# Gate stage of a graph-network kernel: where the broadcast numbers are loaded and the one-hots are made

## What was changed

VectorE makes the one-hots of round n+1 as the last part of `experts(n)`, ahead of `largest` and `sums`. ScalarE issues the load of the numbers of round i+1 ahead of its thirteenth Gelu of round i, not ahead of its first. What is computed is the same.

```diff
@@ experts(n, u), VectorE
                     if x == 0:
                         v.wait_ge(masked, n + 1)
                     choose(n, u, x)
+                if not (isinstance(n, int) and n == K - 1):
+                    make_hot(n + 1)
@@ three(i), VectorE
                         sums(k - 1, u - 1, i)
                     elif not (isinstance(k, int) and k == 0):
                         sums(k - 1, R - 1, i - 1)
-                    make_hot(k + 1)
@@ body(i, attend_before), ScalarE
             def body(i, attend_before):
-                if not (isinstance(i, int) and i == K - 1):
-                    load_near(i + 1)
                 for f in range(NX * FB):
                     if f == 2 * FB:
                         attend_before()
+                    if f == 3 * FB and not (isinstance(i, int) and i == K - 1):
+                        load_near(i + 1)
                     act.wait_ge(up[f], i + 1)
```

## The program it belongs to

```python
a_src = (h * att_src).sum(-1); a_dst = (h * att_dst).sum(-1)
e = leaky_relu(a_src[src] + a_dst[dst], negative_slope=0.2)
e_max = segment_max(e, dst)
ee = exp(e - e_max[dst])
denom = segment_sum(ee, dst)
agg = segment_sum(h[src] * (ee / denom[dst])[:, :, None], dst) + b_gat
scores = layernorm(agg).mean(heads); w = softmax of the top 2 of 4
for ei in range(4):
    hh = gelu(x @ W1[ei] + b1[ei])
    out = out + g[..., None] * (hh @ W2[ei] + b2[ei])
```

## The kernel as it stood

| quantity | value |
| --- | --- |
| time, median of 3 | 5050.0 us (5043.19 to 5057.21) |
| profiled execution | 5053.43 us, span 5051.3 us |
| TensorE busy | 3627.6 us (72%) |
| VectorE busy | 3758.0 us (74%) |
| ScalarE busy | 2383.0 us (47%) |
| GpSimd busy | 3062.9 us (61%) |
| mean granted TensorE clock | 0.871 of full speed |

### One profiled run, no edit

The page is one execution under the profiler, slowest core; times in us unless marked ns, Lnnn a source line. Parts: engine busy times, 40 slices in busy tenths (PEclk is TensorE's granted clock), DMA queues, the critical chain, the costliest instruction groups (busy, mean ns, idle before and its releaser), DMA issues. The chain is left out here.

```text
span 5051.3 us, 83193 instructions
## 1 busy us (share of the span) xinstructions
PE 3627.6 (72%) x20824; PEld 2711.7 (54%) x20825; DVE 3758.0 (74%) x8726; ACT 2383.0 (47%) x8940; POOL 3062.9 (61%) x2824
## 2 busy tenths in 40 slices
PE   5662588888888888888888887436787788788740
PEld 2331366666666656666666665225666666566630
DVE  9995799998998999899989897584444444444538
ACT  3431267776776676677766677173221221121200
POOL 0000677777777777777777775364765666566540
PEclk8775799999999999999999999756888888888865
DMA  4434566666666666666666664483221212112155
GB/s 151 146 119 68 137 170 170 171 167 165 172 169 170 164 172 166 164 169 172 168 169 166 172 173 120 95 232 86 41 42 41 44 38 45 43 38 46 40 158 177
DMA packets 572557, 646.40 MB, mean 128 GB/s; under 512 B 175066, under 2 KB 493456, under 8 KB 572305
## 3 DMA queue, kind: packets, MB, share of 16 engines
q1 hardware_dynamic: 413537, 351.18, 25.3%
q0 software_dynamic: 117824, 249.17, 21.7%
q10 hardware_dynamic: 40944, 43.80, 2.7%
HBM read 490.56 MB, written 153.25 MB: 127 GB/s over the span
## 5 line engine op out<-in xcount | busy, mean ns | idle before, releaser
L1172 POOL DMA_INDIRECT gnn_row<-xlx,gnn_rec x1764 | 2027.6, 1149 | 641.0 <-issue 551.7
L1329 ACT ACTIVATE gnn_row<-gnn_row 128x64 f32<-128x64 f32 x7056 | 1732.2, 340 | 0.0
L2078 POOL DMA_INDIRECT gate_tg<-tab,gate_idx x875 | 836.1, 955 | 474.5 <-issue 260.2
L1234 PE MATMUL gnn_pa<-gnn_row,gnn_hot 128*128 128x281 f32 x3528 | 985.7, 424 | 57.7 <-ACT gnn_row L1329 47.3
L1234 PEld LDWEIGHTS gnn_pa<-gnn_row,gnn_hot 128*128 128x128 f32 x3528 | 669.7, 200 | 232.8 <-ACT gnn_row L1329 67.1
L1215 PE MATMUL gnn_pz<-xr_ab,gnn_hot_t 128*128 x3528 | 688.2, 277 | 0.0
L2223 ACT ACTIVATE gate_hid<-gate_pU,gate_b 128x256 f32<-128x256 f32 x400 | 182.0, 474 | 1064.4 <-DVE gate_hot L1949 633.2
L2142 PE MATMUL gate_pU<-xr_ab,gate_w 128*128 x1600 | 408.8, 414 | 288.6 <-ACT gate_hid L2223 272.5
L903 DVE TENSOR_REDUCE gnn_lg<-gnn_z 128x8 f32<-128x512 f32 x882 | 592.7, 672 | 2.3
L1213 PE MATMUL gnn_pz<-gnn_we,gnn_stk 128*128 128x256 bf16 x1764 | 483.3, 274 | 77.3 <-DMA gnn_stk<-stack 77.3
L2142 PEld LDWEIGHTS gate_pU<-xr_ab,gate_w 128*128 128x128 f32 x1600 | 329.9, 211 | 350.0 <-ACT gate_hid L2223 281.7
(11 more groups left out here) (414 smaller groups left out, 5186.6 us busy)
## 6 DMA issues: line engine op xcount, KB each, us to landing
acc<-gnn_cur SPq DMA_DIRECT2D x441, 140.5 KB
gnn_low<-g_low SPq DMA_DIRECT2D x441, 128.0 KB
gnn_stk<-stack SPq DMA_DIRECT2D x441, 96.0 KB
gnn_row<-xlx,gnn_rec POOLq DMA_INDIRECT x1764
z<-gate_z ACTq DMA_DIRECT2D x100, 256.0 KB, 2.2
mix_z<-z SPq DMA_DIRECT2D x100, 256.0 KB, 6.0
stack<-front_cut SPq DMA_DIRECT2D x25, 768.0 KB, 4.7
gnn_rec<-in_rec SPq DMA_DIRECT2D x441, 34.0 KB
```

Source lines behind the costliest of these rows:

```text
L1172: pool.indirect_dma_start(out=row[:, S * par + G * j + t, 0:WL], out_offset=None, in_=xlx_d, in_offset=bass.IndirectOffsetOnAxis(ap=rec[:, ...
L1234: last = nc.tensor.matmul(pa[g][:, 0:RW], hot[:, g, t, :], row[:, S * par + G * j + t, :], start=(t == 0), stop=(t == G - 1))
L1329: last = nc.scalar.activation(row[:, at, cols], row[:, at, cols], ACT.Copy, scale=row[:, at, D + h:D + h + 1])
L2078: pool.indirect_dma_start(out=tg[:, u, w * TW:(w + 1) * TW], out_offset=None, in_=tab_d, in_offset=bass.IndirectOffsetOnAxis(ap=idx[:, u, ...
```

## A guess before measuring

It took a loop of waits to bound the kernel before, and GpSimd's 43.9 us a round after: 24 rounds at 10.5 us less, 252 us, minus about 30 us, gave 5050 - 222, about 4828 us, range 4790 to 4895 us.

## Timing with the edit

The edit saved 4.5% of the run time.

The changed kernel takes 4817.24 us (4813.53 to 4829.67), beside 5046.59 us of the kernel before in the same runs. The ratio is 0.9549, with a 95% interval of 0.9523 to 0.9575: 229 us less. The forecast was 4828 us.

The account below looks back on a forecast made before the run.

Parts of the forecast that it names:

- the Gelus waited for the sums: Gate stage: ScalarE's Gelus wait 27.9 us a round for VectorE's maxima, sums and one-hots; the change cuts this wait.
- GpSimd's gathers as the new limit: Gate stage: after the change GpSimd, with its issue gaps, sets the round at 43.9 us.
- TensorE's 40.4 us: Gate stage: TensorE's products for four experts, 10.1 us each, need 40.4 us a round.
- some 3 us a round: Gate stage after the change: TensorE's wait for GpSimd, through VectorE, some 3 us.
- The size of the new round: Gate stage: GpSimd's time with issue gaps over 25 rounds, 43.9 us a round, against 54.4 us before.
- 30 us for a fuller VectorE, for restarts and for the end of the stage: Allowance of about 30 us taken off the 252 us saving of the gate stage's 24 rounds.
- the forecast 222 us: Saving forecast for the whole kernel, taken from 5050 us to give about 4828 us.
- The way to the other side: Gate stage: TensorE's clock at only 0.7 makes 40.4 us 57.7 us, kernel about 5130 us; chance of slower 0.02.

## Afterwards

### Why the prediction was right, and where a term was off

**What was cut.** The prediction said that the Gelus waited for the sums, and TensorE and GpSimd through them. That is the main cause of the result. Before the change, ScalarE sat 633.2 us in 23 waits for the one-hots, which VectorE made behind its maxima and sums, and TensorE sat 272.5 us in 23 waits for the Gelus, about 12 us a round. After it both waits are zero. With only the one-hots moved the kernel took 4818.16 us, with only the load moved 4863.81 us, beside 5049.36 us before and 4817.24 us with both: each half cuts the loop, the halves don't add up, and the load in the Gelus adds nothing measurable to the early one-hots. Without the early one-hots the wait moves from the Gelus to TensorE's first one-hot product, where 10 us of other products hide most of it, and 4.2 us are left.

**What took over.** The prediction gave GpSimd's gathers as the new limit, ahead of TensorE's 40.4 us. This was shown: with 33 gathers a chunk in place of 35 the changed kernel took 4752.91 us, 64 us less; with 30 it took 4735.50 us, TensorE being the limit by then. In the kernel before, 30 gathers changed nothing (ratio 1.0009, 0.9995 to 1.0024). TensorE was said to wait some 3 us a round behind them; it waits 64.7 / 25 = 2.6 us.

**The size of the new round.** This is the term that was off. It was worked out as (836.1 + 260.2) / 25 = 43.9 us from the gathers of the kernel before, 955 ns each, and the issue gaps between them. They took 990 ns, so that the round of gathers is (866.5 + 266.4) / 25 = 45.3 us. Of the difference, (866.5 - 836.1) / 25 = 1.2 us a round are longer gathers, and (266.4 - 260.2) / 25 = 0.2 us are twenty issue gaps more: before, they lay inside the waits for the sums and were not counted as gaps. The step that failed is that a gather would last as long as before once it ran beside all of VectorE's work. In the kernel before, GpSimd waited for the very product that reads its buffer (1.85 us on VectorE), and only in two rounds did a gather begin beside it. In the changed kernel one does in 23 of 25 rounds, and a gather of 0.94 us takes up to 2.40 us. In 20 rounds of the trace the gathers beside this product were 24.9 us longer in all, 1.24 us a round. Over 24 rounds both parts together are 35 us.

**Why the sum held.** The prediction took 24 rounds at 54.4 - 43.9 = 10.5 us less, 252 us, and off that 30 us for a fuller VectorE, for restarts and for the end of the stage, without a price for any of them. By the distance from one of ScalarE's Exps of the sums to the next (there is one a round), 24 rounds became 217 us shorter, 9.0 us each, and the stretch from the first one-hots to the first Exp 8.5 us: 225.5 us, against 229 us between the medians. Three parts make this up. Most rounds went from 54.6 to 45.3 us, 9.3 us less and not 10.5, which is the longer gathers. The first four took 40.3 to 41.3 us and not 45.3, since GpSimd's first gather begins 18 us ahead of the first one-hots (3460.2 and 3478.6 us) and it has three buffers to fill: some 19 us more gained, which the prediction had not seen. The last two had been only 40.3 and 44.7 us before, since the last round loads no numbers, and are 46.1 and 45.9 us now: some 24 us that could not be gained. So the end of the stage was rightly left out, the start was missed, and the two nearly cancel. The restarts cost nothing that shows. The closeness of 225.5 us to the forecast 222 us is therefore partly luck: an allowance without a measured price happened to match.

**What didn't come.** The way to the other side was a lower TensorE clock in the denser rounds. The granted clock went from 0.86 to 0.97 of full speed in the stretch from 3900 to 4100 us. In the kernel before it was low behind the idle stretches: sixteen products took 3.62 us without a wait and 5.47 us behind the wait of 12 us.

```profile
3908.09 3.62 PE L2142 MATMUL gate_pU<-xr_ab,gate_w 128*128 x16
...
3923.96 5.47 PE L2142 MATMUL gate_pU<-xr_ab,gate_w 128*128 x16 [12.25 <-ACT gate_hid L2223]
```

TensorE was granted its full clock from 3905.0 to 3911.6 us, and 0.67 of it from 3924.0 to 3929.4 us, right behind the wait. So a part of what the change gave, 5.47 - 3.62 = 1.9 us a round in TensorE's loop, was the clock coming back. That loop, 40.4 + 12.2 + 1.9 = 54.5 us, is the round of 54.6 us before.

### What to carry to other kernels

When a wait closes a loop between engines that are all partly idle, as here, the gain from cutting it is not the wait but the distance to the next limit. Add up that engine's busy time and its issue gaps per round, and check by taking a little work from it, since the same cut must be worth nothing before the change and its full price after. Where two moves cut the same wait, time each alone before counting both. An engine's mean duration from a trace in which it waited out another's work can be too short for a kernel in which the two overlap: here 955 ns became 990. And look at the first and the last rounds by themselves before a saving is multiplied by the number of rounds: four rounds ran ahead of the new limit, and the last had never had the wait.

### What the runs showed of the hardware

A gather of GpSimd that begins while VectorE runs its 128x688 fp32 product of two SBUF tensors (1.85 us) ends 2.58 us after the product began, in each of the 23 rounds of the changed kernel in which one did: one that began 0.19 us in took 2.40 us, one at 0.37 us 2.22 us, one at 0.71 us 1.87 us and one at 0.95 us 1.62 us. The last of these in the trace:

```profile
3650.37 1.84 DVE L2036 TENSOR_TENSOR gate_ph<-gate_tg,gate_ex 128x688 f32<-128x688 f32 x1
...
3651.32 1.62 POOL L2079 DMA_INDIRECT gate_tg<-tab,gate_idx  x1 [0.30 <-issue]
```

All end 0.73 us after the product, where a gather by itself takes 0.94 us. So a part of the gather comes only once VectorE is done. With the product done twice in a row, the gather held by the first one still ended 0.8 us into the second, and the next, begun 1.1 us in, again ended 0.73 us after it.

The Trainium skill says in "SBUF — State Buffer", section "SBUF: two separate sides", that VectorE and GpSimd share one port pair under an exclusive lock, which VectorE takes in its two-port modes, or with two SBUF inputs against a GpSimd operation that reads SBUF. The 2.58 us above agree with a lock held for the whole of an operation with two SBUF inputs. The section goes on that GpSimd can't write the descriptors of its DMAs while VectorE runs in a two-port mode, and that a `tensor_tensor`, which this product is, was not seen to stall a DMA. In that the trace differs, and the measurement decides: beside this `tensor_tensor` an indirect gather of 0.94 us took up to 2.40 us. The gathers beside VectorE's one-hots in bf16 were longer too, up to 1.3 us. That it is this port that holds the gather was not tested by itself; the runs show the overlap and its length.
